# Attention with the maxima inside the score product, and the output part moved between the score groups

## The diff under test

A head's rows are laid out differently. Before, four heads shared 128 rows (32 each). Now two heads share them (64 each), and a head's 64 rows are: key high, key high, key low, ones (on the key side) against query low, query high, query high, and two rows of maxima (on the query side). The two rows of maxima are written by small transfers from `at_cz`, now f32r, into the query tile. So one product of a full 128 rows gives the finished bank. The tail's parts move from between the groups of maxima to between the groups of scores, `at_ot` gets a second buffer, and the working banks are given out anew.

```diff
-        ka = [sb(f"at_ka{i}", [P, NG, SEQ], F32R) for i in range(2)]
-        kb = [sb(f"at_kb{i}", [P, NG, SEQ], F32R) for i in range(2)]
-        qm = [sb(f"at_qm{i}", [P, NG, 4, SEQ], F32R) for i in range(2)]
+        kp = [sb(f"at_kp{i}", [P, PAIRS, SEQ], F32R) for i in range(2)]
+        qp = [sb(f"at_qp{i}", [P, PAIRS, 2, SEQ], F32R) for i in range(2)]
...
+        def maximum_rows(eng, par, e):
+            for c in range(2):
+                eng.dma_start(qp[par][bass.ds(64 * e + MAX_ROW + c, 1), :, e, :].bitcast(F32),
+                              cz[NH * c + e:NH * c + NH:2].bitcast(F32)).then_inc(max_in, 16)
...  (queue of SyncE)
             def step(b, par, front, back, tail):
+                if back:
+                    sp.wait_ge(cz_a, b + 1)
+                    maximum_rows(sp, par, 0)
...
+                for j in range(4):
+                    row, i, e = 64 * (j % 2), j // 2, j % 2
+                    sp.dma_start(queries[bass.ds(row, 2 * HS), :, i, e].bitcast(F32),
+                                 qc[bass.ds(32 * j, 2 * HS)].bitcast(F32)).then_inc(qm_in, 16)
+                    sp.dma_start(queries[bass.ds(row + 2 * HS, HS), :, i, e].bitcast(F32),
+                                 qc[bass.ds(32 * j + HS, HS)].bitcast(F32)).then_inc(qm_in, 16)
...  (ScalarE)
                 if tail:
-                    copy_group(z, NG - 1)
-                if tail:
-                    act.wait_ge(yt_ps, z + 1)
-                    act.copy(flat(y_hi[:]), ps[:, WORK + 1, :]).then_inc(yhi_s, 1)
+                    copy_group(z, NG - 1, ot[new])
                 if front:
                     stage(0)
                 if back:
                     act.wait_ge(cz_ps, b + 1)
-                    act.copy(cz[0:32, :], ps[0:32, PV_BANK, 0:P].bitcast(BF16)).then_inc(cz_a, 1)
+                    act.copy(cz[:], ps[0:2 * NH, PV_BANK, 0:SEQ]).then_inc(cz_a, 1)
+                    act.wait_ge(cz_a, b + 1)
+                    maximum_rows(act, par, 1)
+                if front:
+                    copy_k(0)
+                if back:
                     exponentials(0)
                 if front:
-                    copy_k(0)
                     stage(1)
...
                 if back:
                     exponentials(2)
-                    copy_group(b, 1)
+                    copy_group(b, 1, ot[par])
+                if tail:
+                    act.wait_ge(yt_ps, z + 1)
+                    act.copy(flat(y_hi[:]), ps[:, WORK + 2, :]).then_inc(yhi_s, 1)
+                if back:
                     exponentials(3)
...  (VectorE: the division leaves the place before maxima(2), the low part that before maxima(3))
                 if front:
                     qkv_out(1)
                 if tail:
+                    ... reciprocal and multiplication of both halves
+                if front:
+                    copy_q(0)
+                    rotate(1)
+                    stage_low(v, f, 1)
+                    copy_q(1)
+                if tail:
+                    ... low part of y
                     v.wait_ge(o_ps, z + 1)
                     ... addition to h, statistics
-                if front:
-                    rotate(1)
-                    copy_q(0)
...  (TensorE)
                 def scores(n):
-                        for i, j in enumerate(heads_):
-                            pe.matmul(out[:, i * width:(i + 1) * width], selb[:, 4 * n + j, :],
-                                      cz[:, SEQ - width:SEQ], start=i == 0, stop=False, skip_group_check=True)
-                        pe.matmul(out, ka[par][:, n, keys], x, start=False, stop=False, skip_group_check=True)
-                        pe.matmul(out, kb[par][:, n, keys], x, start=False, stop=True,
-                                  skip_group_check=True).then_inc(sc_ps, 1)
+                        if c < 2:
+                            last = pe.matmul(out, kp[par][:, 2 * n + c, 0:P], qp[par][:, 2 * n + c],
+                                             start=True, stop=True)
+                        else:
+                            for i in range(2):
+                                last = pe.matmul(out[:, i * SEQ:(i + 1) * SEQ], kp[par][:, 2 * n + i, P:SEQ],
+                                                 qp[par][:, 2 * n + i, :, P:SEQ], start=True, stop=True)
+                        last.then_inc(sc_ps, 1)
...  (order in TensorE's step, after the last group of maxima and qkv(1))
+                if tail: transposes of at_ot, once v of the front is out of its bank
                 if back:
-                    pe.wait_ge(cz_a, b + 1)
-                    scores(0)
+                    pe.wait_ge(qm_in, 128 * b + 128)
                 if front:
                     heads(0)
                 if back:
+                    pe.wait_ge(cz_a, b + 1)
+                    pe.wait_ge(max_in, 64 * b + 64)
+                    scores(0)
                     scores(1)
                     weigh(b, vx[par], 0)
                 heads(1); scores(2); weigh 1
+                if tail: transposes of y
                 scores(3); weigh 2
+                if tail: product with W_o
```

More of the change, by code:

```diff
@@ L590, in step @@
                 f, new = b + 1, 1 - par
[L591 to L597, removed]
+                keys = kp[new][:].rearrange("p (n i) s -> p n i s", i=2)
+                sp.wait_ge(hd_k, 4 * f + 4)
+                for j in range(4):
+                    sp.dma_start(km[bass.ds(32 * j, 32), :, j, :].bitcast(F32),
+                                 keys[bass.ds(64 * (j % 2), 32), :, j // 2].bitcast(F32)).then_inc(km_in, 16)
+                if isinstance(b, int):
+                    sp.wait_ge(masks, f + 2)
+                queries = qp[new][:].rearrange("p (n i) e s -> p n i e s", i=2)
+                sp.wait_ge(hd_q, 2 * f + 2)
+                for j in range(4):
+                    row, i, e = 64 * (j % 2), j // 2, j % 2
[3 more added lines that the diff above has]
+                                 qc[bass.ds(32 * j + HS, HS)].bitcast(F32)).then_inc(qm_in, 16)
             steps(sp, step)
@@ L802, in step @@
                     qkv_out(0)
[L803 to L812, removed]
                 if back:
@@ L827, in step @@
                     v.wait_ge(mx_v, UNITS * b + UNITS)
-                    v.tensor_scalar(cb[:, :, 0, :], cm[:], -1.0, None, ALU.mult).then_inc(cb_v, 1)
+                    v.tensor_scalar(cb[:, :, 0, :].bitcast(F32R), cm[:], -1.0, None, ALU.mult).then_inc(cb_v, 1)
                     v.wait_ge(cb_v, 2 * b + 1)
-                    v.scalar_tensor_tensor(out=cb[:, :, 1, :], in0=cm[:], scalar=-1.0, in1=cb[:, :, 0, :],
-                                           op0=ALU.mult, op1=ALU.subtract).then_inc(cb_v, 1)
+                    v.scalar_tensor_tensor(out=cb[:, :, 1, :].bitcast(F32R), in0=cm[:], scalar=-1.0,
+                                           in1=cb[:, :, 0, :], op0=ALU.mult, op1=ALU.subtract).then_inc(cb_v, 1)
                 if front:
@@ L839, in step @@
                 if tail:
+                    for t in range(NT):
+                        v.wait_ge(ot_ps, NT * z + t + 1)
+                        acc = ps[:, WORK + 1 - t].rearrange("p (h d) -> p h d", h=NH)
+                        v.reciprocal(rc[:, t], acc[:, :, HS]).then_inc(rc_v, 1)
+                    for t in range(NT):
+                        acc = ps[:, WORK + 1 - t].rearrange("p (h d) -> p h d", h=NH)
+                        v.wait_ge(rc_v, NT * z + t + 1)
+                        v.tensor_tensor(yv[:, t].rearrange("p (h d) -> p h d", h=NH), acc[:, :, 0:HS],
+                                        rc[:, t].unsqueeze(2).to_broadcast([P, NH, HS]), ALU.mult).then_inc(y_v, 1)
+                if front:
[4 more added lines that the diff above has]
+                if tail:
+                    v.wait_ge(yhi_s, z + 1)
+                    v.tensor_tensor(flat(y_lo[:]), ps[:, WORK + 2, :], flat(y_hi[:]).bitcast(F32),
+                                    ALU.subtract).then_inc(ylo_s, 1)
                     v.wait_ge(o_ps, z + 1)
@@ L842, in step @@
                     tok = h_all[:, bass.ds(NT * z, NT), :]
-                    v.tensor_tensor(tok, ps[:, WORK + 1, :].rearrange("p (t d) -> p t d", t=NT), tok,
+                    v.tensor_tensor(tok, ps[:, WORK + 2, :].rearrange("p (t d) -> p t d", t=NT), tok,
                                     ALU.add).then_inc(o_v, 1)
-                if front:
-                    rotate(1)
-                    copy_q(0)
-                if tail:
                     v.wait_ge(o_v, z + 1)
@@ L912, in heads @@
                     pe.wait_ge(st_lo[t], 2 * f + 2)
-                    for i, st in enumerate((st_q, st_ka, st_kb)):
+                    for i, (st, bank) in enumerate(((st_q, 2), (st_k, 0), (st_k, 1))):
                         if t == 0:
                             if i == 0:
+                                pe.wait_ge(qk_v, NT * f + 2)
                                 pe.wait_ge(v_v, NT * f + 2)
```

(80 more changed lines are left out.)

80 lines of the change are left out of this document (35 added, 45 removed).

## What the kernel has to compute

```python
h = tok(...x...)                         # diagonal state-space kernel, 256 long
xn = layernorm(h)
qkv = xn @ W_attn.T + b_attn             # 16 heads of 16
q, k = rope(q), rope(k)
scores = q @ k.T / sqrt(16)              # per head, causal
w = softmax(scores)
h = h + (w @ v) @ W_o.T + b_o
h = h + moe(layernorm(h))                # shared expert and 8 experts, top 2
```

## Where the time went without the edit

| | |
|---|---|
| time, median of 3 runs (lowest to highest) | 665.83 us (662.73 to 666.57) |
| the profiled execution | 660.8 us, its span 658.9 us |
| attention loop, turned maxima of the first and of the last batch begin | 153.0 us and 353.2 us, so 28.6 us a batch |
| TensorE busy from 224 to 320 us | 93.54 of 96 us, granted clock 1.00 |
| VectorE busy from 224 to 320 us | 65.75 of 96 us |
| ScalarE busy from 224 to 320 us | 45.95 of 96 us |
| GpSimd busy from 224 to 320 us | 39.39 of 96 us |
| tail of a batch on VectorE, in the stage of maxima | division 0.36 and 0.75 us, low part 0.68 us |
| tail of a batch on VectorE, after the stage of maxima | addition to h 0.68 us, statistics 0.74 us |
| normalisation of the next batch but one, on VectorE | 0.73 us |
| exponential of a score bank | 0.60 us, 0.65 us from one to the next where it waits for TensorE |

### Its profile

The page is one execution under the profiler, slowest core; times in us unless marked ns, Lnnn a source line. Parts: engine busy times, 40 slices in busy tenths (PEclk is TensorE's granted clock), DMA queues, the critical chain, the costliest instruction groups (busy, mean ns, idle before and its releaser), DMA issues. The chain is left out here.

```text
span 658.9 us, 12310 instructions
## 1 busy us (share of the span) xinstructions
PE 475.0 (72%) x3984; PEld 363.0 (55%) x3999; DVE 459.2 (70%) x895; ACT 251.4 (38%) x474; POOL 277.3 (42%) x310
## 2 busy tenths in 40 slices
PE   0004336557999999999998468758929999999910
PEld 0013335444676676767665346546718888888810
DVE  7999975976668595866845256985646777777717
ACT  0312223314462635436263236446633444444400
POOL 0099997547252542525351311211024555555310
PEclk9996568779999999999999968779869999999975
DMA  6200002020201202021120042026542222222219
GB/s 154 81 0 2 0 0 71 6 65 1 64 21 46 65 0 64 0 64 28 35 64 1 5 165 96 32 67 253 161 146 69 72 80 72 80 80 72 56 47 359
DMA packets 29354, 45.17 MB, mean 69 GB/s; under 512 B 4816, under 2 KB 20944, under 8 KB 28816
## 3 DMA queue, kind: packets, MB, share of 16 engines
q1 hardware_dynamic: 22688, 26.23, 14.6%
q0 software_dynamic: 4464, 14.42, 6.5%
q10 hardware_dynamic: 2176, 4.19, 1.8%
HBM read 27.14 MB, written 9.31 MB: 55 GB/s over the span
## 5 line engine op out<-in xcount | busy, mean ns | idle before, releaser
L755 DVE TENSOR_REDUCE at_cm<-psum 128x2 f32<-128x512 f32 (+1 forms) x96 | 60.3, 682 | 47.7 <-remote 46.8
L422 PE MATMUL psum<-s_a_re,s_zc 128*32 128x64 f32 x512 | 25.3, 297 | 78.0 <-DVE s_a_re L316 56.6
L644 POOL TENSOR_SCALAR_AFFINE_SELECT at_pt<-at_pt 128x512 f32<-128x512 f32 x64 | 42.8, 678 | 59.5 <-ACT at_pt L679 57.2
L679 ACT ACTIVATE at_pt<-psum 128x512 f32<-128x512 f32 x96 | 55.9, 600 | 18.7 <-PE psum L966 16.1
L422 PEld LDWEIGHTS psum<-s_a_re,s_zc 128*32 128x32 f32 x512 | 17.8, 162 | 79.3 <-issue 79.3
L1709 POOL DMA_INDIRECT ex_xin<-x_scratch,fetch_i x39 | 37.8, 969 | 55.5 <-SPq L1620 37.6
L1760 PE MATMUL ex_ps<-w_all,ex_h_hi 128*128 x156 | 59.4, 415 | 0.4 <-issue 0.4
L1715 POOL DMA_INDIRECT y_scratch<-ex_y,place_i x39 | 38.4, 986 | 50.3 <-DVE ex_y L1838 50.3
L627 POOL TENSOR_TENSOR at_m<-at_qk,at_rope 128x256 f32<-128x256 f32 x32 | 33.3, 1061 | 54.0 <-DVE at_qk L763 54.0
L1796 ACT CAST ex_h_hi<-ex_ps 128x512 fp32r<-128x512 f32 x39 | 22.9, 586 | 72.1 <-PE ex_ps L1750 72.1
L1743 PE MATMUL ex_ps<-w_all,ex_x_hi 128*128 x156 | 49.7, 400 | 0.8 <-DVE ex_x_lo L1813 0.8
(11 more groups left out here) (274 smaller groups left out, 1413.3 us busy)
## 6 DMA issues: line engine op xcount, KB each, us to landing
ro_wst<-in_rw SPq DMA_DIRECT2D x16, 512.0 KB, 3.8
at_km<-at_ka SPq DMA_DIRECT2D x32, 128.0 KB, 2.6
at_qm<-at_qc SPq DMA_DIRECT2D x32, 128.0 KB, 2.6
co_y<-y_scratch ACTq DMA_DIRECT2D x8, 512.0 KB, 6.8
x_scratch<-shared_place POOLq DMA_DIRECT2D x4, 512.0 KB, 2.9
shared_place<-in_b_all POOLq DMA_DIRECT2D x1, 2048.0 KB, 7.9
out<-h_all SPq DMA_DIRECT2D x8, 256.0 KB, 5.1
s_c_re<-in_x_t SPq DMA_DIRECT2D x2, 512.0 KB, 7.2
```

The source lines that it names most:

```text
L422: last = pe.matmul(ps[half][32 * j:32 * j + 32, 64 * q:64 * q + 64], zc[half][:, 4 * q + j, :], a[half][:, 4 * q + j].rearrange("p b l -> ...
L644: g.affine_select(out=d, in_=d, compare_op=ALU.is_ge, fill=0.0, base=0, pattern=[[0, 4], [1, P]], channel_multiplier=-1).then_inc(msk_g, 1)
L679: act.activation(pt[n % 2][:, c * 512:(c + 1) * 512], ps[:, SCORE + u % 4, :], ACT.Exp, scale=1.0 / math.sqrt(HS)).then_inc(ex_a, 1)
L755: v.tensor_reduce(dst, ps[:, SCORE + u % 4].rearrange("p (h k) -> p h k", h=4 if c == 0 else 2), AX_X, ALU.max).then_inc(mx_v, 1)
```

## A guess before measuring

TensorE was taken to bound the attention loop. A gain of 0.2 us in each of six full batches and about 3 us each in the first and last made 7 us in all: 659 us, range 647 to 672 us.

## Measured

Run time went up by 0.97%.

The changed kernel takes 670.58 us (667.92 to 672.83, 11 runs) where the kernel before takes 663.20 us in 11 runs on the same chips. The ratio is 1.0097, with a 95% interval of 1.0072 to 1.0122: slower by 1%. 659 us had been predicted.

A forecast was written before the change was run, and what follows sets the result against it.

The forecast's parts named there:

- other side: Tail's serial chain between last scores and next maxima, 1.5 us longer in six batches: 672 us; slower by over 1%, chance 0.16.
- TensorE bounds the loop, and its freed time won't be the gain: Attention loop: TensorE is the limit, about 6 us a batch is relieved, but other chains take over.
- The stage of maxima falls to about 11.5 us: Batch's part up to the end of the negated maxima, 13.06 us: loses division and low part on VectorE, about 1.55 us.
- The stage of scores takes 17.1 us: Batch after its negated maxima: 17.1 us instead of 15.78; output product near 15.0, then addition, statistics, normalisation.
- TensorE keeps its clock: Attention loop: the sum assumed full clock; a lower clock on a less busy TensorE was named only as a risk.
- The first and the last batch gain 3 us each: Attention's first and last batch: each lacks a part of the chain, so about 3 us gained in each.
- The first exponential comes 4.9 us after the maxima: Start of the stage of scores: transfer of maxima, transposes and k copies come first, so 4.9 us instead of 1.9.

## Afterwards

### Why the prediction was wrong

The kernel was forecast at 659 us, faster by 1%, and takes 670.6 us, slower by 1%. That other side had been priced, as a serial chain between the last scores and the next maxima, at 672 us, though its own terms, 1.5 us more in each of six batches than in the forecast, add up to 668.

**The main cause.** The output part of a batch stood in the stage of maxima, which took 13.06 us with it and takes 11.67 without, and the change moved it to where it ends in a chain that nothing hides: low part of y, product with W_o, addition, statistics, normalisation, and only then the next maxima. Two runs show it. With this move alone, and the score products as before, the kernel took 691.4 us, 4.1% more, and a full batch at the full clock 32.2 us instead of 28.7. With the whole change, and only the normalisation taken out of that chain and put where VectorE stood idle, a full batch at the full clock fell from 29.2 to 28.4 us, by the normalisation's own 0.73 us, and the kernel took 663.5 us, level with the kernel before (ratio 1.0005). In the profiles the attention won back 4.2 of its 7.2 us by this; where the other 3 us of the medians come from is open. The one product per bank then pays for most of the move: from 691.4 to 670.6 us. The move is not all of it: with the output part put back alone the kernel still took 668.8 us, because another chain, through the keys (below), then ends last.

**TensorE bounds the loop, and its freed time won't be the gain.** Right. TensorE was busy for 4.5 us less of each full batch (23.4 instead of 27.9 us; the forecast had put the relief at about 6), and full batches got longer.

**The stage of maxima falls to about 11.5 us.** Near enough: 11.67 us. It would be 0.5 less, but the first negation of the maxima now takes 0.66 us instead of 0.18, beside an instruction of GpSimd.

**The stage of scores takes 17.1 us.** This step failed, as a size. It took 17.5 us in a batch at full clock and 18.6 us in one with a stretch at the lower clock. At the full clock the link that was mis-sized is the product with W_o. The high part of y was put at 12.7 us after the maxima and the low part at 13.4; they ended at 12.5 and 13.3. From the low part to the product's result the forecast had 1.6 us, and it took 2.1: put at 15.0 us, the result was read at 15.4 us at the full clock and at 16.2 us at the lower. Addition, statistics and normalisation took the 2.1 us they had been given.

**TensorE keeps its clock.** The sum assumed it, and only the sentence on the other side doubted it. Three of the five full batches had a stretch at the lower level and took 30.0 to 30.3 us, against 29.2 and 29.4 us: about 0.9 us each, together near half of the 5.7 us that the five lost. This is read from one kernel's batches. The run made to raise the clock, with every score product twice, left such stretches in place (676.0 us), so the share of the clock in the 7 us is not proven by a run. Together with the stage of scores it makes a full batch 29.8 us on average where 28.6 had been forecast; over the five measured ones, 5.7 us lost where 0.2 us each had been forecast as a gain. Even that gain was counted from the longest batch of the kernel before, 28.84 us; the other four took 28.6 to 28.7.

**The first and the last batch gain 3 us each.** This is the other step that failed, and it weighs as much. The first gained 0.9 us and the last one lost 1.4 us behind its maxima, with 0.2 us gained ahead of them. The forecast's reason was that these batches lack a part of the chain. But in the last one no transposes stand ahead of the scores, so the transfer of the maxima is bare: TensorE waited 2.7 us for it and then ran at the lower level for nearly 5 us. The output part's new place isn't what it lost there: with the output part put back, the last batch took 23.6 us from its negated maxima on, against 23.0 in the changed kernel and 21.6 in the one before.

**The first exponential comes 4.9 us after the maxima.** Right at the full clock, where it came at 4.8 us; in the batches with a stretch at the lower level it came at 5.6 to 5.8. What a late first exponential costs stays open. With the first scores put ahead of the transposes it came at 4.8 to 5.0 us, hardly earlier, while the high part of y ended 1 to 2 us later and the kernel took 683.0 us. The transposes hide the transfer of the maxima.

**What the sum left out: the keys.** With the output part back in its old place and one product per bank kept, the kernel took 668.8 us and full batches at full clock the same 28.6 us as before the change, although TensorE is busy for 4.4 us less of each. There it waited 1.2 to 1.7 us a batch for the transfer of the keys to the tile of the maxima. With two of those four transfers also left out, so that half of the heads subtract nothing as their maximum, it took 652.8 us (ratio 0.988), 27.3 us a batch. So the second reason for the missing gain is shown too: behind the products stood a chain of copies and transfers of almost the same length. It stands close in the new order as well: with the normalisation taken out of the other chain, TensorE waited 1.4 us for the keys in one full batch of five, and that batch took 29.4 instead of 28.4 us.

### What to carry to other kernels

Before moving work out of one stage into another, ask of each stage which engine ends last in it; work of an engine that has spare time there is free, and stops being free where it moves. Freed time on the busiest engine is worth only the distance to the next chain: look for the transfers and the small vector instructions that now stand between the last result and the next stage, and put what depends on nothing new (here the normalisation) into a wait that the trace shows. When an experiment takes a transfer off one queue, don't issue it from the engine that sets the pace.

### What the runs showed of the hardware

Issuing transfers holds an engine up. ScalarE, given two of the key transfers of 128 KB to issue, spent 1.57 us on the two issues and had 1.77 us between its last key copy and its next exponential, where it had none before. A full batch went from 28.6 to 30.7 us, with a stretch at the lower clock in each. The Trainium skill, "Trainium Kernel Development and Optimization", section Key Constraints, says that transfers from SyncE, ScalarE and GpSimd share the same engines and that "issuing from several engines concurrently only saves the sequencer's issue time". The trace agrees that issue time is what such a move shifts, some 0.6 us for each transfer on SyncE's queue, and adds that on a busy engine this time delays the work behind it.

A small instruction of VectorE can take as long as one of GpSimd beside it. The negation of 32 numbers in each partition took 0.66 us when GpSimd had just begun a subtraction, and ended together with it, at 215.68 and 215.64 us. It took 0.18 us in the kernel before, where GpSimd was nearly through, and 0.18 us in the changed kernel's last batch, where GpSimd stood idle. The Trainium skill, "GPSIMD Engine Reference", section Specifications, says that GpSimd's interfaces to SBUF are shared with VectorE, with contention for VectorE's instructions in a 2-port mode or with two inputs from SBUF. The 0.48 us would fit that if the negation, with one such input, ran in a 2-port mode, which no run here shows. It stood between the last maxima and their turning in each full batch.

TensorE's clock can fall in one batch and stay up in the next, with the same work. In the batch whose negated maxima ended at 215.91 us, TensorE stood idle for 0.63 us, began its transposes at 216.99 us, and was granted the lower level from about 218.1 to 221.5 us. In the next batch it did the same at the same distance and kept 1.00. From 218.5 to 222.0 us it was busy 3.22 of 3.50 us at a granted clock of 0.57, and in the same stretch of the next batch (248.8 to 252.3 us) 2.77 of 3.50 us at 1.00. The first figure is higher because the lower level stretches the same matmuls.
